# Other stages' work moved out of the gelu stretches, and the query-shifting product moved ahead of them

**Profile.** One profiled execution on the slowest core, in us unless ns is written; L12 is line 12 of the kernel. 1 busy time (PEld: TensorE's weight loads), 2 busy tenths in 40 slices (PEclk: granted clock), 3 DMA queues, 4 the chain that ended last, 5 costly groups with the idle time before them and its releaser, 6 DMA issues. The chain is left out here.

```text
span 4021.5 us, 66841 instructions
## 1 busy us (share of the span) xinstructions
PE 3390.8 (84%) x25360; PEld 2185.8 (54%) x25360; DVE 2651.4 (66%) x5570; ACT 2553.2 (63%) x4979; POOL 1587.7 (39%) x1940
## 2 busy tenths in 40 slices
PE   3888999989888889898998989999898888888855
PEld 2444555656555456565555656655565555555544
DVE  4667567676677776767677676667767777777410
ACT  1445666666667676666766666676666666766733
POOL 1102225253363634426253442425344453635253
PEclk8788999989889899999999999999999989998877
DMA  6000223222223232323332232323223232322344
GB/s 215 1 1 14 95 78 120 78 96 87 87 98 99 97 103 94 106 80 105 95 111 89 96 101 84 117 79 113 88 95 101 82 110 87 112 92 94 114 142 149
DMA packets 219044, 382.67 MB, mean 95 GB/s; under 512 B 23784, under 2 KB 170600, under 8 KB 218600
## 3 DMA queue, kind: packets, MB, share of 16 engines
q0 software_dynamic: 55040, 255.34, 18.8%
q1 hardware_dynamic: 163688, 123.05, 10.2%
HBM read 297.05 MB, written 83.90 MB: 95 GB/s over the span
## 5 line engine op out<-in xcount | busy, mean ns | idle before, releaser
L1170 DVE TENSOR_REDUCE neg_max<-two 128x2 fp32r<-128x1024 f32 x1024 | 1245.5, 1223 | 643.9 <-PE two L698 636.1
L876 ACT ACTIVATE probs<-bank 128x512 f32<-128x512 f32 x2048 | 1115.3, 599 | 469.7 <-PE bank L718 466.2
L718 PE MATMUL bank<-Qs,Km 32*128 32x512 f32 x2048 | 620.7, 518 | 29.0 <-ACT probs L876 20.7
L801 PE MATMUL bank<-w_rows,hid 128*128 128x128 f32 x3840 | 574.5, 297 | 52.1 <-ACT hid L904 36.3
L730 PE MATMUL bank<-probs,val 128*32 128x512 f32 x4096 | 597.8, 658 | 5.1 <-ACT head_out L881 1.7
L801 PEld LDWEIGHTS bank<-w_rows,hid 128*128 128x128 f32 x3840 | 508.8, 205 | 156.0 <-ACT hid L904 55.6
L698 PE MATMUL two<-Km,Qs 32*128 32x512 f32 x2048 | 532.3, 517 | 70.6 <-DVE neg_max L1170 63.6
L904 ACT ACTIVATE hid<-bank,w_rows 128x256 f32<-128x256 f32 x960 | 385.5, 480 | 83.7 <-PE bank L791 76.1
L1418 POOL TENSOR_TENSOR y_sb<-y_sb,w_rows 128x256 f32<-128x256 f32 x240 | 179.2, 747 | 611.2 <-ACT y_sb L913 610.2
L698 PEld LDWEIGHTS two<-Km,Qs 32*128 32x128 f32 x2048 | 197.0, 190 | 394.1 <-DVE neg_max L1170 191.8
L1394 POOL DMA_INDIRECT xs<-parts,row_of x256 | 256.5, 1002 | 195.8 <-DVE w_row_of L1273 131.1
(11 more groups left out here) (261 smaller groups left out, 5906.1 us busy)
## 6 DMA issues: line engine op xcount, KB each, us to landing
xg<-xs SPq DMA_DIRECT2D x240, 256.0 KB
ys<-y_sb SPq DMA_DIRECT2D x240, 128.0 KB, 1.8
xs<-x SPq DMA_DIRECT2D x12, 640.0 KB, 16.6
x<-in_x SPq DMA_DIRECT2D x16, 256.0 KB, 3.6
xs<-parts,row_of POOLq DMA_INDIRECT x256, 2.4
y_g<-ys,row_of POOLq DMA_INDIRECT x256
out<-x SPq DMA_DIRECT2D x16, 256.0 KB, 2.5
w_rows<-all_w,w_row_of POOLq DMA_INDIRECT x240, 5.5
```

What stands on the lines that cost most here:

```text
L718: pe.matmul(for_act("s", n, step, g)[:], Km[rows, t % 2, P * kt:P * (kt + 1)], Qs[rows, t % 2, :], start=True, stop=True).then_inc(act_fil ...
L801: last = pe.matmul(dst[:, 0:P], hid[:, tile % 2, c, P * h:P * (h + 1)], w2, start=(c == 0), stop=(c == HC - 1))
L876: act.activation(probs[:, step % 2, g, :], filled("s", n, step, g)[:], ACT.Exp, scale=SCALE).then_inc(act_freed, 1)
L1170: dve.tensor_reduce(neg_max[:, t % 2, qt, cols], filled("max", n, t, qt, half)[:].rearrange("p (g k) -> p g k", g=2), AX_X, ALU.max, negat ...
```

**Starting point.**

| | before |
|---|---|
| time, median of 3 runs | 4026.98 us (4025.26 to 4033.04) |
| profiled execution, its own time | 4023.36 us |
| span of its trace | 4021.5 us |
| TensorE products busy | 3390.8 us (84%) |
| VectorE busy | 2651.4 us (66%) |
| ScalarE busy | 2553.2 us (63%) |
| GpSimd busy | 1587.7 us (39%) |
| mean granted TensorE clock | 0.924 of full |

**Task.**

```python
h = x + attention(layer_norm(x, ln1_w, ln1_b), w_qkv, b_qkv, w_o, b_o)      # 16 heads of 8 channels
return h + moe_ff(layer_norm(h, ln2_w, ln2_b), w_gate, w1, b1, w2, b2)

def layer_norm(x, w, b, eps=1e-05):
    mu = jnp.mean(x, axis=-1, keepdims=True)
    var = jnp.mean(jnp.square(x - mu), axis=-1, keepdims=True)
    return (x - mu) * lax.rsqrt(var + eps) * w + b

def moe_ff(...):        # 8 experts, top 2, hidden width 512
    probs = jax.nn.softmax(t @ w_gate, axis=-1)
    tw, ti = lax.top_k(probs, TOP_K)
    ...
    h = jax.nn.gelu(t @ w1[e] + b1[e]) @ w2[e] + b2[e]
```

**Change tried.** Cells of the other stages (in `when_retention`, `when_scan`, `when_front` and `when_routing`) are passed through a new function, `outside`, which squeezes each quarter's times into the 84% behind the gelu stretch, so none of them stands between the hidden products. The shifting product `qm` goes from 11/16 of the way through the stretch to just ahead of it, the third `pv` of a quarter goes ahead of the last maximum, and the last `pv` of a run and the cells after it go behind the stretch. Several offsets of the routing and of the experts' ranking and scattering are moved. In the routing's layer norm the weight and bias now enter in ScalarE's copy of the transposed tokens (with two more columns loaded), and two VectorE operations put them into `tn` behind that copy, ahead of the split. In the diff `g_turn` is ScalarE's; `g_normal` and `g_split` are VectorE's.

```diff
+def outside(cells):
+    return [(np.floor(4 * at) / 4 + (BURST + (1 - BURST) * (4 * at % 1)) / 4, cell) for at, cell in cells]
+
 def when_retention(n):
...
-    return [(first + span * i / len(names), (name[0], n, *name[1:])) for i, name in enumerate(names) if name]
+    return outside([(first + span * i / len(names), (name[0], n, *name[1:])) for i, name in enumerate(names) if name])

 def when_front(n):
-    out = [(n - 0.475, ("f_stats", n)), (n - 0.455, ("f_newton", n)), (n - 0.42, ("f_normal", n, 0)),
-           (n - 0.41, ("f_normal", n, 1)), (n - 0.39, ("f_turn", n)), (n - 0.365, ("f_q", n)), (n - 0.345, ("f_k", n)),
-           (n - 0.34, ("f_split_q", n)), (n - 0.315, ("f_v", n)), (n - 0.305, ("f_split_k", n))]
+    out = outside([(n - 0.48, ("f_stats", n)), (n - 0.46, ("f_newton", n)), (n - 0.41, ("f_normal", n, 0)),
+                   (n - 0.405, ("f_normal", n, 1)), (n - 0.38, ("f_turn", n)), (n - 0.355, ("f_q", n)),
+                   (n - 0.34, ("f_k", n)), (n - 0.33, ("f_split_q", n)), (n - 0.31, ("f_v", n)),
+                   (n - 0.295, ("f_split_k", n))])
...
 def when_attention(n):
...
-        out.append((at + (BURST - 0.05) / 4, ("qm", n, t)))
+        out.append((at - 0.004, ("qm", n, t)))
...
-                out.append((here + (1 - BURST) / TT / 8 + 0.005, ("pv", n, step - 1)))
+                out.append((here + (0.005 if kt == TT - 1 else (1 - BURST) / TT / 8 + 0.005), ("pv", n, step - 1)))
...
-    return out + [(n + 1.01, ("pv", n, STEPS - 1)), (n + 1.022, ("keep", n, NG - 1)),
-                  (n + 1.034, ("turn_out", n, NG - 1)), (n + 1.05, ("ctx", n)), (n + 1.068, ("proj", n))]
+    return out + [(n + 1.041, ("pv", n, STEPS - 1)), (n + 1.052, ("keep", n, NG - 1)),
+                  (n + 1.064, ("turn_out", n, NG - 1)), (n + 1.085, ("ctx", n)), (n + 1.1, ("proj", n))]

 def when_routing(r):
-    names = (("g_stats", 0.085), ("g_newton", 0.105), ("g_normal", 0.14), ("g_turn", 0.17), ("g_logits", 0.195),
-             ("g_split", 0.205), ("g_pick", 0.22), ("g_weigh", 0.245))
-    return [(r + 1 + at, (name, r)) for name, at in names]
+    names = (("g_stats", 0.085), ("g_newton", 0.11), ("g_normal", 0.15), ("g_turn", 0.18), ("g_logits", 0.205),
+             ("g_split", 0.215), ("g_pick", 0.235), ("g_weigh", 0.255))
+    return outside([(r + 1 + at, (name, r)) for name, at in names])

 def when_experts(m):
-    out = [(b + 1.27, ("k_rank", m))]
-    out += [(b + 1.305 + 0.0175 * i, ("scatter", m, i)) for i in range(4 * TT)]
+    out = [(b + 1.305, ("k_rank", m))]
+    out += [(b + 1.335 + 0.0165 * i, ("scatter", m, i)) for i in range(4 * TT)]
...
             def g_turn(r):
-                act.copy(tT, filled("g_turn", r)[:]).then_inc(act_freed, 1)
+                act.activation(tT, filled("g_turn", r)[:], ACT.Identity,
+                               bias=ln_wb[:, 3:4], scale=ln_wb[:, 2:3]).then_inc(act_freed, 1)
...
             def g_normal(r):
...
-                for t in range(TT):
-                    last = dve.scalar_tensor_tensor(tn[:, t, :], z[:, r % 2, t, :], m_mv[:, t, 0:1], ln2_w[:],
-                                                    ALU.subtract, ALU.mult)
-                link(last)
-                for t in range(TT):
-                    last = dve.scalar_tensor_tensor(tn[:, t, :], tn[:, t, :], m_small[:, 2, t:t + 1], ln2_b[:],
-                                                    ALU.mult, ALU.add)
-                last.then_inc(g_normed, 1)
+                normal(tn, z[:, r % 2], m_mv, m_small[:, 2, :]).then_inc(g_normed, 1)

             def g_split(r):
...
-                dve.wait_ge(g_normed, r + 1)
+                dve.wait_ge(act_freed, act_ring.count("g_turn", r))
+                link(dve.tensor_tensor(tn[:], tn[:], ln2_w[:].unsqueeze(1).broadcast_to([P, TT, C]), ALU.mult))
+                link(dve.tensor_tensor(tn[:], tn[:], ln2_b[:].unsqueeze(1).broadcast_to([P, TT, C]), ALU.add))
                 dve.tensor_copy(parts[:, r % 2, :, 0, :], tn[:]).then_inc(g_hi, 1)
```

More of the change, by code:

```diff
@@ L275, in build @@
         w_o = sb("w_o", [P, P])
-        ln_wb = sb("ln_wb", [P, 2])
+        ln_wb = sb("ln_wb", [P, 4])
         w_gate = sb("w_gate", [P, NE])
@@ L475, in _ @@
                 load(w_o[:], a["L0_ffn_w_o"])
-                for i, n in enumerate(("ln1_w", "ln1_b")):
+                for i, n in enumerate(("ln1_w", "ln1_b", "ln2_w", "ln2_b")):
                     load(ln_wb[:, i:i + 1], a["L0_ffn_" + n].rearrange("(p o) -> p o", o=1))
```

**Effect.** The edit cost 4.4% of the run time.

| | before | after |
|---|---|---|
| time, median of 4 runs | 4027.09 us (4025.26 to 4033.04) | 4204.54 us (4203.87 to 4210.79) |
| ratio | 1 | 1.0441 (95%: 1.0423 to 1.046) |
| span of the trace | 4021.5 us | 4202.3 us |
| TensorE products busy | 3390.8 us | 3540.5 us |
| VectorE busy | 2651.4 us | 2662.8 us |

The change costs 177 us. No engine has more to do: ScalarE's busy time is the same, VectorE's is 11 us longer. TensorE's busy time is 150 us longer with the same 25,360 products, and its mean granted clock is lower.

The account below looks back on a forecast made before the run. ScalarE limits inside a gelu stretch, mostly TensorE outside, in one fixed order of cells, so waits at the borders count. Terms -25 - 50 + 54 + 5 = -16 us gave 4011 us, 8 in 10 between 3945 and 4080.

Parts of the forecast that it names:

- 5 us of new waiting: TensorE at the shifting product, now close behind the last maximum: few waits for neg_max, averaging 0.96 us, +5 us.
- its old wait: TensorE's 49.4 us in 57 stretches at the shifting product, gelu holding its bank; claimed to move to the fourth hidden product.
- the products in between cover the last maximum: Between last maximum and shifting product: the spreading products and their banks lie there, so few waits for neg_max, +5 us.
- the strongest way to the other side: VectorE, pressed into 84% of each quarter, finishes the last maximum late in 64 of 128: 61 us, time near 4072 us.
- 54 us of new waits: TensorE in 62 stretches where other stages' cells had filled the time: once they are gone, 62 x 0.87 us of waiting appears.
- 50 us of freed gelu time: Gelu's 76.1 us wait for its products, mostly from other cells between them: about 50 us of it should go.
- 25 us off TensorE's wait for tn: Routing normalisation: a shorter VectorE path ahead of the transposition cuts TensorE's wait for tn from 36.9 to about 12 us.
- The operation that the prediction priced at 0.36 us: VectorE's plain tensor_scalar ahead of the routing's transposition: four take 1.4 us in place of 4.7 us.

**Why the prediction was wrong.**

The prediction was 4011 us, a little faster; measured were 4204.54 us, ratio 1.0441 (1.0423 to 1.046).

**The main cause.** Two of the moves cost about 110 to 120 us each, and the gain of the squeeze gives back some 40 us. The product that shifts the queries, moved alone in the kernel before, took the time from 4032.04 to 4150.14 us; put back in the changed kernel it took it from 4204.54 to 4095.25 us. The new times for the end of the attention, the routing and the ranking, added to a kernel with only retention and scan squeezed, took it from 3990.38 to 4109.98 us. With both, TensorE spends more time at 1.2 GHz, half its clock: 771 instead of 611 us for the product's move alone, 714 instead of 535 us for the routing's times. Its products were at work at half clock for 637 instead of 470 us and for 536 instead of 317 us. Half of that growth, 84 of the 125 us and 110 of the 110 us by which the traces' spans grew, is an estimate of the clock's own share.

**The step that failed: the moves were priced by waits alone.** The prediction put 5 us of new waiting on the shifting product's move and let its old wait move along ("I expect this wait to stay and move to the fourth hidden product"). It put nothing on the new times of the routing, and it had no term for TensorE's clock, as if a product cost the same wherever it stands. The old wait did move: 49.4 us at the shifting product became 54.1 us at the hidden products. But the product's move cost 118 us alone and the routing's times 120 us, and both came with more time at half clock.

**What the product's move costs, in parts.** The prediction reasoned that the products in between cover the last maximum. They don't: the product waited 96.9 us in 63 places, and ScalarE stood 194.0 us behind it. Without that wait the changed kernel took 4156.15 us, so the wait is worth about 50 of the 109 us. The prediction named a late last maximum as the strongest way to the other side, with 64 waits and 61 us. The number of waits was nearly right, each was longer (1.54 instead of 0.96 us), and the reason given for them, VectorE pressed by the squeeze, is not needed: moved without any squeeze the product waited 52.0 us as well. But even the right wait is less than half of what the move costs.

The other 61 us come with a lower clock. Without the wait for the maxima TensorE still had 823 us at half clock, against 548 us with the product put back. What holds the clock is shown for the 14 short stretches, those with a single expert tile. In the 64th stretch, one of them, TensorE without the product was busy 2.74 of 4 us, waited 0.93 us for a bank, and ran at 1.2 GHz for the next 8 us; with it, it was busy 3.76 of 4 us and stayed at 2.4 GHz. Unused products of the same size at the old place took the time at half clock in the periods of these stretches from 181 to 68 us, and the kernel became 29 us faster (4156.15 to 4127.18 us) with more work for TensorE. In the 102 other periods the same products took it only from 416 to 389 us, where the product itself makes it 287 us, and saved no time. Why the clock falls there stays open; the product's place in ScalarE's ring of three banks is a rival that was not tested.

Time at half clock is not a price either. With the third product with the values put back behind the last maximum the changed kernel had 880 us at half clock instead of 790 us and took 4197.68 us, no more than the changed kernel's 4204.54 us. With the shifting product put back it had 548 us, fewer than the kernel before the change (611 us), and was 63 us slower than that. So the two estimates above are rough.

The Trainium skill, page "TensorE: Matmul & The Clock Gate", section "A second HAM failure mode: psum-queue depth-cycling", tells of another kernel in which short idle gaps between groups of products that cycle through PSUM banks make the clock go up and down. The short stretch agrees, with gaps of 0.93, 0.32 and 0.19 us ahead of the fall. The section before it in the Trainium skill, "HAM oscillation — how this bites in real kernels", tells of waits for a DMA, of 3 to 5 us, after which each block of products starts at half rate. Here the wait of 2.35 us for a maximum was shorter, and the hidden products behind it spanned 0.41 us instead of 0.28 us.

**The squeeze was priced with the wrong sign.** The prediction set 54 us of new waits for emptied stretches against 50 us of freed gelu time. Retention and scan squeezed alone gave -42 us (3990.38 us), and TensorE's wait at the shifting product was 49.5 us there, as before: the 54 us did not come. With everything but the product's move done it was 74.9 us, 25 us more. Gelu's wait for its products fell from 76.1 to 15.2 us in the whole change; with the product put back it was 44.1 us, so nearly half of that gain is the product's leaving and not the squeeze.

**The new layer norm took the wait away, but no time.** The prediction took 25 us off TensorE's wait for tn, the routing's normalised tokens. With the shifting product put back in both, that wait was 89.2 us with the old norm and 65.3 us with the new one, 24 us less, as said. Yet the times were 4082.88 us with the old and 4095.25 us with the new norm, with overlapping intervals. In the whole change the wait rose, from 36.9 to 65.2 us; it rises with the old norm too, to 149.2 us with retention and scan squeezed alone.

The operation that the prediction priced at 0.36 us took 0.70 us here (4 x 0.70 = 2.8 us instead of 1.4 us). The trace after shows where: the 48 of the 128 that ran while GpSimd had an elementwise tensor operation under way took 1.30 us on average, the other 80 took 0.34 us. The old form does the same before, 1.12 us for 78 and 0.34 us for 50. So its 0.82 us was a matter of what ran beside it and not of the form: put back at the changed kernel's place, the old operation took 0.72 us. VectorE's sum for the norm and the split is 81.9 + 27.1 + 21.8 + 19.8 = 151 us against 97.3 + 36.5 + 13.3 = 147 us.

**What the routing's times do.** They put the ranking close behind the weighing (32.4 us of waits for its mask in 15 places, 0.9 us without these times) and the kept outputs' transposition close behind their copy (27.4 us). These new waits, 59 us, are about what the wait for tn lost (149.2 to 89.3 us); the time at half clock is what grew. Which of the three (the attention's end, the routing, the ranking) does it was not taken apart and stays open, as does why the clock falls.

**What to carry to other kernels.**

Price a move by more than the waits at the two places. Before moving work away from a stretch in which TensorE waits for another engine, ask what TensorE will do there instead, and read the granted clock behind the place. Then test it: unused products at the old place show in one run whether filling it is what counts, and here they did so for one kind of stretch and not for the other. One example is one example; average over all stretches of a kind before calling it the cause.

When a change has several parts with separate offsets, price each one. Here the squeeze gained 42 us while two other parts lost over 100 us each, and the sum hid it: the kernel with the squeeze and the front's new times alone took 3976.66 us (ratio 0.9867).

**What the runs showed of the hardware.**

TensorE's clock fell after gaps that each lasted under a microsecond: in the short stretch shown, 0.93, 0.32 and 0.19 us amid products stood ahead of 8 us at half clock. In the short stretches work that no one reads held the clock (181 to 68 us at half clock), and the kernel became 29 us faster; in the others the same work changed little (416 to 389 us).

Less time at half clock is not always less time: the changed kernel with the shifting product put back had 548 us of it and took 4095.25 us, the kernel before 611 us and 4032.04 us.

The same small VectorE operation on a 128x128 tile took 1.30 us while GpSimd had an elementwise tensor operation under way, and 0.34 us otherwise.
